# Two attention layers on eight cores: score matmuls of 32 rows on two row groups in the last stage

## The diff under test

The two matmuls of a chunk read 32 rows each: the first from rows 0 to 31, the second from rows 32 to 63. The keys stand twice, in rows 0 to 31 and 32 to 63 of `th`; the first half of the columns stands in rows 0 to 31 of `qs`, the second half in rows 32 to 63. So a chunk is now block j of each half of x, and the order of chunks, and the slices that `fill` takes, change with it. The copies that zeroed rows 32 to 127 of `qs` are gone; the copies of the keys are doubled, split and waited for later.

```diff
--- before.py
+++ after.py
@@ -65,16 +65,12 @@
     THIRDS = N // (2 * UW)
     QW = UW // 4
     P_SLOTS, P_PAIRS = 6, 3
-    FREED = 4 * QW + 2 * UW
     Z_PAIR = 2
     NORMALISE = (8, 14)
-    assert (N - FREED) % QW == 0
     TT = T // THIRDS
     B_UNITS = THIRDS * T * 2
     assert THIRDS * 2 * UW == N
 
-    ZERO_EACH = 28
-    ZEROS = (N - FREED) // QW + 3
     X1 = H // (2 * QW)
     X_SETS = X1 // 2
     VT = 4
@@ -95,12 +91,7 @@
     OWN_BLOCKS = OWN // BANK
     EXTRA = OWN - OWN_BLOCKS * BANK
     assert OWN_BLOCKS == 2 and 0 < EXTRA <= 128
-    first_a, first_b = list(range(3)), list(range(CH, CH + 3))
-    others = [k for k in range(BLOCKS) if k not in first_a + first_b]
-
-    others.sort(key=lambda k: k % CH // (CH // 3))
-    CHUNKS = [first_a[:2], first_b[:2], [first_a[2], first_b[2]]] + [others[k:k + 2] for k in range(0, len(others), 2)]
-    NJ = len(CHUNKS)
+    NJ = CH
     OWN_CHUNKS = 3
     JW = 2 * BANK
     X_RING = 2
@@ -109,6 +100,8 @@
     KEPT = 8
 
 
+    K_FIRST, K_LATER = QW // 128, 4 * QW // 128
+    assert K_LATER > P_EARLY
     PIECES = [(k, c) for k in range(OWN_BLOCKS) for c in range(2)]
     PW1 = BANK // 2
     BUFFERS = 3
@@ -236,7 +229,7 @@
         y_copied, z_mm, z_copied, z_inv, y_done = (sem(n) for n in ("y_copied", "z_mm", "z_copied", "z_inv", "y_done"))
         q3_added = [sem(f"q3_added{u}") for u in range(2)]
         wo_mm, x1_done = sem("wo_mm"), sem("x1_done")
-        q_zero, qk_mm, qk_hi_done, qk_done, k_in = (sem(n) for n in ("q_zero", "qk_mm", "qk_hi_done", "qk_done", "k_in"))
+        qk_mm, qk_hi_done, qk_done, k_first_in, k_in = (sem(n) for n in ("qk_mm", "qk_hi_done", "qk_done", "k_first_in", "k_in"))
         q_in = [sem(f"q_in{k}") for k in range(X_SETS)]
         v_mm, v_out, v_done, last_vw_done = (sem(n) for n in ("v_mm", "v_out", "v_done", "last_vw_done"))
         t_mm, t_max, t_exp = sem("t_mm"), sem("t_max"), sem("t_exp")
@@ -409,37 +402,31 @@
 
 
 
-            def move(dst, k, h, e, first, last):
-                to = dst[0:D, :].rearrange("p (h m e n) -> p h m e n", h=2, e=2, n=QW)
+            def move(dst, k, h, e, first, last, rows=0):
+                to = dst[rows:rows + D, :].rearrange("p (h m e n) -> p h m e n", h=2, e=2, n=QW)
                 at = C * e + D * k
                 return sp.dma_start(to[:, h, first:last, e, :].bitcast(F32), qk[at:at + D, h, first:last, :].bitcast(F32))
 
-            def zero_rows(at, end):
-                return sp.dma_start(qs[D:K, at:end].bitcast(F32).rearrange("p (a n) -> p a n", n=128),
-                                    warm[0:K - D, :].unsqueeze(1).broadcast_to((K - D, (end - at) // 128, 128)))
-
-            for k, at in enumerate(range(FREED, N, QW)):
-                sp.wait_ge(p_summed, ZERO_EACH * (k + 1))
-                zero_rows(at, at + QW).then_inc(q_zero, 16)
             g = 2 * (B_UNITS // 2 - P_PAIRS) + 1
             sp.wait_ge(p_used, g + 1)
             sp.wait_ge(p_summed, g + 1)
             for u in range(2):
                 sp.wait_ge(q3_added[u], 16 * dma_sums(g - 1 + u))
-            zero_rows(4 * QW, FREED).then_inc(q_zero, 16)
-            zero_rows((THIRDS % 2) * 2 * QW, (THIRDS % 2 + 1) * 2 * QW).then_inc(q_zero, 16)
             sp.wait_ge(z_mm, THIRDS)
-            zero_rows((THIRDS - 1) % 2 * 2 * QW, ((THIRDS - 1) % 2 + 1) * 2 * QW).then_inc(q_zero, 16)
             for k in range(X_SETS):
                 sp.wait_ge(qk_done, 2 * (k + 1))
                 for e in range(2):
                     for h in range(2):
-                        move(qs, 0, h, e, 2 * k, 2 * k + 2).then_inc(q_in[k], 16)
-                    if k == 0:
-                        move(th, 1, 0, e, 0, 2).then_inc(q_in[k], 16)
-            for e in range(2):
-                move(th, 1, 0, e, 2, X1).then_inc(k_in, 16)
-                move(th, 1, 1, e, 0, X1).then_inc(k_in, 16)
+                        move(qs, 0, h, e, 2 * k, 2 * k + 2, D * h).then_inc(q_in[k], 16)
+                    if k == 0 and e == 0:
+                        for rows in (0, D):
+                            move(th, 1, 0, e, 0, 2, rows).then_inc(q_in[k], 16)
+            for rows in (0, D):
+                move(th, 1, 0, 1, 0, 2, rows).then_inc(k_first_in, 16)
+            for rows in (0, D):
+                for e in range(2):
+                    move(th, 1, 0, e, 2, X1, rows).then_inc(k_in, 16)
+                    move(th, 1, 1, e, 0, X1, rows).then_inc(k_in, 16)
 
 
             parts = [(k * BANK, (k + 1) * BANK, own_added, k + 1) for k in range(OWN_BLOCKS)]
@@ -654,11 +641,9 @@
                 _, t, j = SLOTS[r]
                 if t == 0 and j in (0, 3, 6):
                     pe.wait_ge(q_in[j // 3], 16 * (6 if j == 0 else 4))
-                if t == 0 and j == 0:
-                    pe.wait_ge(q_zero, 16 * ZEROS)
                 for c in range(2):
-                    at = CHUNKS[j][c] * BANK
-                    mm = nc.tensor.matmul(buffer(r)[:, c, :], th[:, t * 128:(t + 1) * 128], qs[:, at:at + BANK],
+                    at = c * H + j * BANK
+                    mm = nc.tensor.matmul(buffer(r)[:, c, :], th[D * c:D * c + D, t * 128:(t + 1) * 128], qs[D * c:D * c + D, at:at + BANK],
                                           start=True, stop=True)
                 mm.then_inc(t_mm, 1)
 
@@ -688,11 +673,11 @@
                 k, c = PIECES[piece]
                 if piece == 0 and t < T - 1:
                     pe.wait_ge(vw_done, GROUP_OF[t] + 1)
+                if c == 0 and t == T - 1:
+                    pe.wait_ge(last_vw_done, k + 1)
                 for h in range(2):
-                    if piece == 0 and t == T - 1:
-                        pe.wait_ge(last_vw_done, h + 1)
-                    mm = nc.tensor.matmul(ps[C * h:C * h + C, 6 + k, c * PW1:(c + 1) * PW1], vw[:, t % KEPT, h, :],
-                                          p1(t)[:, h, k * BANK + c * PW1:k * BANK + (c + 1) * PW1],
+                    mm = nc.tensor.matmul(ps[C * h:C * h + C, 6 + k, c * PW1:(c + 1) * PW1], vw[:, t % KEPT, k, :],
+                                          p1(t)[:, k, h * BANK + c * PW1:h * BANK + (c + 1) * PW1],
                                           start=(t == 0 and c == 0), stop=(t == T - 1), skip_group_check=True)
                 mm.then_inc(fill_mm, 1)
 
@@ -726,8 +711,11 @@
                 if t == 0 and j in V_AFTER:
                     project_v(V_AFTER[j])
                 if t == 1 and j == 0:
-                    pe.wait_ge(k_in, 64)
                     pe.wait_ge(v_out, V_JOBS)
+                if t == K_FIRST and j == 0:
+                    pe.wait_ge(k_first_in, 32)
+                if t == K_LATER and j == 0:
+                    pe.wait_ge(k_in, 128)
                 if r:
                     scores1(r)
                 if (t, j) in FILL_AFTER:
@@ -867,7 +855,8 @@
                 scores = buffer(r).rearrange("p a n -> p (a n)")
                 if j < 2:
                     if j == 0 and t == P_EARLY:
-                        act.wait_ge(k_in, 64)
+                        act.wait_ge(k_first_in, 32)
+                        act.wait_ge(k_in, 128)
                     if j == 0 and t >= P_RING:
                         act.wait_ge(fill_mm, len(PIECES) * (t - P_RING + 1))
                     to = p1(t)[:, j, :]
```

## The computation

```python
def _L1_conv_ref(x, Wq, bq, Wk, bk, Wv, bv):
    B, C, H, W = x.shape          # 2, 64, 96, 96; q and k have 8 channels
    xf = x.reshape(B, C, N)       # N = 9216
    q = jnp.einsum('dc,bcn->bnd', Wq, xf) + bq
    k = jnp.einsum('dc,bcn->bdn', Wk, xf) + bk[:, None]
    v = jnp.einsum('dc,bcn->bdn', Wv, xf) + bv[:, None]
    attn = jnp.einsum('bnd,bdm->bnm', q, k)
    attn = jax.nn.softmax(attn, axis=-2)
    out = jnp.einsum('bcm,bnm->bcn', v, attn)
    return out.reshape(B, C, H, W) + x
```

## Baseline

| | |
|---|---|
| time before, median of 2 runs | 1874.58 us (1874.55 to 1874.61) |
| the profiled execution's own time | 1864.72 us |
| its span on the slowest core | 1862.9 us (cores: 1860.0 to 1862.9) |
| PE busy | 1738.6 us (93%) |
| DVE busy | 1804.8 us (97%) |
| ACT busy | 1728.2 us (93%) |
| POOL busy | 393.3 us (21%) |
| last stage | from about 1090 us to the end |

### Its profile

How to read it: one execution, slowest core, us unless ns; L and a number is a source line. 1 busy time by engine, 2 the same in 40 slices (tenths; PEclk the granted TensorE clock), 3 DMA queues, 4 the chain that set the end, 5 groups by cost and what they waited for, 6 DMA issues and landing times.

```text
span 1862.9 us, 26477 instructions; the slowest of 8 cores (1860.0 to 1862.9 us)
## 1 busy us (share of the span) xinstructions
PE 1738.6 (93%) x9514; PEld 885.5 (48%) x9514; DVE 1804.8 (97%) x1911; ACT 1728.2 (93%) x2403; POOL 393.3 (21%) x569
## 2 busy tenths in 40 slices
PE   9999999999999999999999978888888888888888
PEld 6666666664444444444444445433333333333334
DVE  7999999999999999999999989999999999999998
ACT  7888888889999999999999969999999999999997
POOL 3472220012222222221222221010110101010111
PEclk9999999999999999999999999999999999999999
DMA  5000000003444244443444430000000000000000
GB/s 113 1 1 2 1 1 1 1 4 69 70 69 69 55 68 70 69 68 55 68 71 66 72 78 1 1 1 1 1 1 1 1 1 1 1 1 1 1 1 14
DMA packets 45308, 54.20 MB, mean 29 GB/s; under 512 B 4168, under 2 KB 43352, under 8 KB 45176
## 3 DMA queue, kind: packets, MB, share of 16 engines
q0 software_dynamic: 29328, 40.71, 13.3%
q1 hardware_dynamic: 15848, 11.79, 2.9%
HBM read 2.87 MB, written 0.59 MB: 2 GB/s over the span
## 4 chain that ended last, share of the span: by engine, by line
PE 56%; ACT 29%; issue 7%; DVE 7%; SPq 0%; DMA 0%; POOL 0%; DVEq 0%; ACTq 0%
ACT ps L880 19%; PE ps L474 18%; PE ps L546 17%; PE ps L555 15%; DVE negm L978 4%; ACT p_third L880 4%; ACT p_late L880 3%; PE ps L519 2%; ACT p_early L880 1%; PE ps L661 1%; PE ps L719 1%; DVE psum_p L965 1%; DVE absd L927 1%; ACT p L817 1%; PE ps L694 1%
## 5 line engine op out<-in xcount | busy, mean ns | idle before, releaser
L978 DVE TENSOR_REDUCE negm<-ps 128x1 f32<-128x1024 f32 x648 | 740.7, 1216 | 11.1 <-PE ps L661 10.4
L661 PE MATMUL ps<-qs,th 128*128 128x512 f32 x1296 | 474.1, 447 | 102.7 <-ACT ps L880 63.5
L880 ACT ACTIVATE ps<-ps,negm 128x1024 f32<-128x1024 f32 x432 | 470.6, 1089 | 0.8 <-DVE negm L978 0.2
L817 ACT ACTIVATE p<-ps 128x1024 f32<-128x1024 f32 x432 | 411.4, 1028 | 24.5 <-PE ps L546 22.0
L965 DVE TENSOR_TENSOR psum_p<-p,psum_p 128x1536 f32<-128x1536 f32 (+1 forms) x286 | 430.0, 1558 | 3.3 <-ACT p L817 3.3
L927 DVE CUSTOM_DVE_ANT_1 absd<-ps,absd 128x920 f32<-128x920 f32 (+1 forms) x360 | 380.4, 1114 | 15.8 <-PE ps L474 13.9
L474 PE MATMUL ps<-psd,th 128*128 128x460 f32 (+3 forms) x1440 | 375.1, 399 | 2.8 <-DVE part L927 1.8
L546 PE MATMUL ps<-th,ph 98*128 98x512 f32 x1296 | 361.9, 414 | 2.0 <-DVE part L927 1.4
L661 PEld LDWEIGHTS ps<-qs,th 128*128 128x128 f32 x1296 | 193.0, 188 | 354.7 <-ACT ps L880 222.6
L765 ACT ACTIVATE absd<-ps 128x920 f32<-128x920 f32 (+1 forms) x360 | 323.7, 940 | 27.0 <-PE ps L474 11.5
L546 PEld LDWEIGHTS ps<-th,ph 98*128 98x128 f32 x1296 | 226.8, 188 | 178.5 <-ACT p L817 89.3
(11 more groups left out here) (109 smaller groups left out, 949.2 us busy)
## 6 DMA issues: line engine op xcount, KB each, us to landing
q<-p POOLq DMA_DIRECT2D x138, 192.0 KB, 3.0
q<-p_more POOLq DMA_DIRECT2D x69, 192.0 KB, 3.0
x_sb<-x SPq DMA_DIRECT2D x9, 256.0 KB, 6.1
qs<-warm SPq DMA_DIRECT2D x12, 144.0 KB, 2.6
th<-warm SPq DMA_DIRECT2D x1, 1152.0 KB, 14.1
psd<-warm SPq DMA_DIRECT2D x1, 1152.0 KB, 19.5
qs<-warm SPq DMA_DIRECT2D x1, 1152.0 KB, 8.7
qs<-qk SPq DMA_DIRECT2D x12, 96.0 KB, 2.2
```

The source lines that it names most:

```text
L661: mm = nc.tensor.matmul(buffer(r)[:, c, :], th[:, t * 128:(t + 1) * 128], qs[:, at:at + BANK], start=True, stop=True)
L817: nc.scalar.activation(p_pair(pair)[:, j * 2 * BANK:(j + 1) * 2 * BANK], ps[:, bank:bank + 2, :].rearrange("p a n -> p (a n)"), ACT.Exp).t ...
L880: nc.scalar.activation(to, scores, ACT.Exp, bias=negm[:, s, n, j:j + 1], accum_out=ssum[:, s, n, j:j + 1]).then_inc(t_exp, 1)
L978: nc.vector.tensor_reduce(negm[:, s, n, j:j + 1], buffer(r).rearrange("p a n -> p (a n)"), AX.X, ALU.max, negate=True).then_inc(t_max, 1)
```

## On the chip

New time over old: 1.0629, so slower.

The changed kernel is slower: against runs of the kernel before on the same chips the ratio is 1.0629 (95% interval 1.0616 to 1.0642), that is 1991.58 to 1993.37 us against some 1874.6 us.

What follows compares the result with a forecast made beforehand. VectorE bounds the last stage before the change; at half clock TensorE would, losing about 1.5 us in some 70 tiles, 100 us. Some 60% of it gives 1874.6 + 60 = 1935 us, range 1866 to 1990 us.

Steps and rivals of the forecast that it cites:

- VectorE sets the pace before the change: Last stage: VectorE busy 197.40 of 200 us, its row maxima taking 10.3 us a tile of nine chunks.
- the 7.7 us of waiting: VectorE's total wait for score matmuls from 1120 us to the end; the most that VectorE could give back.
- the case in which the clock stays: Last stage, strongest other side: clock at 1.00, only the 7.7 us of waiting shrink, about 1870 us; within 2% had 0.43.
- The pair on two row groups overlaps: A chunk's two score matmuls overlap on separate row groups, ending after about 0.5 us instead of 0.73 us.
- The clock does not stay at 1.00: Last stage: TensorE's work falls from 9.2 to about 7.1 us a tile on a quarter of the rows, lowering its clock.
- The cost at half clock: Last stage: 9 x 0.73 + 4 x 1.3 = 11.8 us a tile, about 1.5 us lost in some 70 tiles, 100 us.
- the share of the stage at half clock: Last stage: slower matmuls fill gaps and may bring the clock back, so some 60% of the 100 us loss, 60 us.

## Review

### Why the direction was right and the size wrong

**Main cause.** The score matmuls of the last stage use 32 of 128 rows, and with them TensorE's granted clock on core 4 was 1.00 from 1091 to 1094 us, 0.77 from 1094 to 1097 us and 0.50 from 1097 to 1100 us, some 6 us into the stage; from 1300 to 1900 us it was 0.50 or 0.51 in each window of 200 us. With nothing changed but the rows (32 instead of 128, on one row group, one matmul behind the other) core 2 shows 1.00, 0.64 and 0.50 in the same three windows of 3 us and 0.50 from 1300 to 1500 us, and the kernel took 2144.5 us. With the whole change and two dummy matmuls of 128 rows in every chunk that has no value product (24 in a row ahead of them) the clock was 1.00 from 1110 to 1830 us and the kernel took 1.0029 times (1.0017 to 1.0040) the time before, where without dummies it was 1.0629 times (1.0616 to 1.0642).

**VectorE sets the pace before the change: right.** In 200 us it was busy 197.40 us. With those two dummies, at a clock of 1.00, it was at 198.62 us, and 60 tiles took 623.74 us instead of 629.55 us. So the shorter pair of score matmuls gave back no more than the 7.7 us of waiting that the forecast allowed for the case in which the clock stays.

**The pair on two row groups overlaps: right.** It took 0.50 us instead of 0.73 us at clock 1.00, as forecast. From 1300 to 1700 us on core 4 a single score matmul took 0.39 to 0.51 us before, where a pair took 0.73 us, and 0.49 to 0.50 us in the run with two dummies, where a pair took 0.50 us: there the two ran side by side. The overlap even helped at a clock of 0.50: a pair took 0.79 us where in the run with 32 rows on one row group it took 1.05 to 1.22 us (core 2, at 1109.53 and 1126.41 us), and the whole change took some 1992 us where 32 rows without overlap took 2144.5 us.

**The clock does not stay at 1.00: right, and the reason needed a run.** The prediction gave two reasons together, less busy time and fewer rows. Fewer rows were enough by themselves. With 32 rows and no overlap TensorE was busy 197.89 of 200 us at a clock of 0.50; with 128 rows it had been busy 169.73 us at 1.00.

**The cost at half clock: right for most tiles, too low for the first and the last ones.** The forecast had 0.73 us for a pair and 1.3 us for a piece of the value products, from these 11.8 us of TensorE's work in each tile, and 1.5 us lost. Measured were 0.79 us and 1.12 us, so 9 x 0.79 + 4 x 1.12 = 11.6 us. Over 60 tiles in the middle of the stage core 4, whose clock in the first layer was 1.00 (from 465 to 1000 us), took 711.82 us instead of 629.55 us: 1.37 us lost a tile. TensorE was not quite full there (182.63 of 200 us); a product piece behind a pair holds the next pair back (1.12 us from 1504.12 us), and from 1120 us on VectorE waited 91.1 us for scores in 181 waits and 14.7 us for the flushes. Core 4's span grew by 1977.5 - 1860.9 = 116.6 us; the 34 us that remain lie in the first eight and the last four tiles, where 1.5 us a tile gives 18 us. Why these lost more was not tested. Near the start stand 23 groups of three dummy matmuls that both kernels have, each 1.65 us at half clock instead of 0.83 us.

**The step that failed: the share of the stage at half clock.** The prediction took 60% of the full loss; that slower matmuls would fill the gaps and might bring the clock back was an estimate of the author's. They did fill them: TensorE went from 169.73 to 182.63 busy us in 200. The clock did not come back: it was 0.50 or 0.51 in every 200 us window from 1300 to 1900 us. So the whole loss came, 118 us instead of 60, and the 1991.58 us of the fastest run lies above the upper end of 1990 us. With the share at 1 the same sum would have given 1975 us; the first eight and the last four tiles are most of the other 17 us.

**What else was ruled out.** The new order of the chunks alone took 1863.55 us, where the kernel before had 1863.42 us at best. The switching between score pairs and value products, several times in each tile, was a rival: that it costs time by itself. With the clock at 1.00 no loss shows: VectorE was busy 198.62 of 200 us with all the switches in place, and the 60 tiles took no longer than before.

**What stays open.** In this stage 32 and 64 rows gave 0.50 and 128 rows 1.00; nothing between 64 and 128 was run. What the overlap by itself would do to the clock was not measured: with 128 rows the two matmuls of a pair ran one behind the other (0.73 us). The dummies add rows and busy time at once (196.26 busy us of 200 with two dummies, 182.63 without), so they show that the loss goes when the clock is 1.00 (a ratio of 1.0029) and not which of the two lifted it. Whether two dummies in each gap would have lifted it without the 24 in a row ahead of them was not run.

### What to carry to other kernels

Rows of a matmul that multiply zeros were not free to take away here (clock 1.00 with 128 rows; 0.50 and 2144.5 us with 32): where TensorE is not the engine that sets the pace, look at what its granted clock will do before counting a shorter matmul as a gain. When a change makes TensorE's work thinner, read the granted clock window by window, and if it falls, do the whole sum at half clock: TensorE, busy 197.89 of 200 us, did not bring itself back from 0.50. If the overlap is wanted all the same, try a few matmuls of 128 rows in TensorE's gaps: here the clock was 1.00 with two small ones in every chunk that had no value product, behind 24 in a row, and three already got in the way (TensorE busy 200.00 of 200 us, ratio 1.0152). Here the two only undid the loss: with them the kernel was no faster than before (1.0029 times).

### What the runs showed of the hardware that was not expected

The clock stayed at 0.50 with TensorE busy 91% of the time (182.63 of 200 us) and even 99% (197.89 of 200 us), both with score matmuls of 32 rows; that it would be 0.50 with 64 rows too (197.19 of 200 us busy) was not expected. In the changed kernel it rose for a few microseconds where matmuls of 128 rows stood close together (0.81 from 1940 to 1944 us on core 4, behind a flush and with value products after every chunk) and fell again (0.62 in the next 4 us, 0.50 from 1952 to 1960 us). With two dummies in each gap, the first 24 of them in a row took 7.26 us (from 1106.43 us), and the clock went from 0.50 to 1.00, as core 4's windows of that run show:

```profile
1105.00:1108.00 3.00, 2.58 (x11) 1.88 (x10) 2.52 (x3) 1.84 (x5) 2.36 (x1) 0.50 1.12 195
1108.00:1111.00 3.00, 3.00 (x21) 3.00 (x20) 0.00 (x0) 1.13 (x2) 1.11 (x3) 0.69 0.03 5
1111.00:1114.00 3.00, 3.00 (x27) 2.68 (x25) 0.00 (x0) 0.00 (x0) 0.00 (x0) 1.00 0.00 0
```

The dummies multiply zeros, and so do 96 of the 128 rows of the score matmuls in the kernel before: in both the clock was 1.00 from 1300 to 1500 us.
